# Second attention: q laid out in a zeroed buffer for 128-row score products, with the maxima eleven heads ahead

## The edit

- A transfer from SBUF to SBUF spreads `q_xt` (and `q_xt2`) into `q_pad` (`q_pad2`), where each head has a full 128-partition operand with its own 32 rows filled and the rest zero. Each batch has four transfers for each of the two.
- The four products of a head use all 128 rows, with the zeros in the other heads' places. They are issued as scores, scores, maxima, maxima, not alternately. `fill` is gone.
- `LEAD` goes from 6 to 11, the turn of q and k is three batches ahead and not two, and the loop has one more prologue step. The turn of q with the maxima goes to a bank of `ps_pv`, in slot 6.
- The pads are cleared once: `q_pad` by GpSimd behind the qkv stage, `q_pad2` by VectorE at the start of `attn_b`. GpSimd clears the two maximum rows of `q_x` in each batch. Buffers are placed anew to make room.

```diff
-        LEAD = 6
+        LEAD = 11
         def run_batches(eng, step):
-            for k in range(-2, 2):
+            for k in range(-3, 1):
...
         def attn_b_sp(sp):
...
+            def pad(sp, p, src, dst, copied, padded):
+                sp.wait_ge(copied, 1)
+                sp.sem_inc(copied, -1)
+                for j in range(4):
+                    s = slice(32 * j, 32 * j + 32)
+                    sp.dma_start(dst[s, p % 2, :, j, :, :], src[s, p % 2, :, :, :]).then_inc(padded, 16)
+            def step(sp, k, p):
+                if is_pair(k, 1):
+                    pad(sp, p + 1, q_xt, q_pad, b_qt_copied, b_padded)
+                if at(k, 0):
+                    sp.wait_ge(b_cleared, 1)
+                if is_pair(k):
+                    pad(sp, p, q_xt2, q_pad2, b_qt2_copied, b_padded2)
+                if is_pair(k, 3):
+                    load(sp, k + 3, (p + 3) % 4)
...
         def qkv_pool(pool):
             run_pairs(pool, pair_norm_pool)
+            pool.memset(q_pad[...], 0.0)
...
         def split(pool, p):
+                pool.memset(q_x[:, p, :, :, NX:NX + 2], 0.0)
...
         attn_b_dve
+            dve.memset(q_pad2[...], 0.0)
+            dve.drain().then_inc(b_cleared, 1)
...
             def scores_max(hd, p, half):
-                s = 32 * (hd % 4)
                 i = mm(pe, ps_sim[:, hd % 2, half * 2 * P:half * 2 * P + 2 * P],
-                       q_xt[s:s + NX, p % 2, hd // 4, half, :],
-                       k_xt[s:s + NX, p % 4, hd // 4, :, :].rearrange("p s r -> p (s r)"))
+                       q_pad[:, p % 2, hd // 4, hd % 4, half, :],
+                       k_xt[:, p % 4, hd // 4, :, :].rearrange("p s r -> p (s r)"))
...
-            def fill(hd, p):
-                mm(pe, ps_w[:, hd % 2, :], ident16[:, :],
-                   k_xt[:, p, 0:2, :, :].rearrange("p u s r -> p (u s r)"))
-
             def scores(hd, p, half):
-                s = 32 * (hd % 4)
                 i = mm(pe, ps_w[:, hd % 2, half * 2 * P:half * 2 * P + 2 * P],
-                       k_xt[s:s + NX + 2, p, hd // 4, half, :],
-                       q_xt2[s:s + NX + 2, p % 2, hd // 4, :, :].rearrange("p s r -> p (s r)"))
+                       k_xt[:, p, hd // 4, half, :],
+                       q_pad2[:, p % 2, hd // 4, hd % 4, :, :].rearrange("p s r -> p (s r)"))
...
             def step(pe, k, p):
                 if is_pair(k):
-                    pe.wait_ge(b_qt2_copied, 1)
-                    pe.sem_inc(b_qt2_copied, -1)
+                    pe.wait_ge(b_padded2, 64)
+                    pe.sem_inc(b_padded2, -64)
...
                     if is_pair(k):
                         scores_free(pe)
-                        fill(s, p)
+                        scores(s, p, 0)
+                        scores(s, p, 1)
                     if there:
+                        if hd == 0:
+                            pe.wait_ge(b_padded, 64)
+                            pe.sem_inc(b_padded, -64)
                         scores_max_free(pe)
-                    for half in range(2):
-                        if is_pair(k):
-                            scores(s, p, half)
-                        if there:
-                            scores_max(hd, p + ahead, half)
+                        scores_max(hd, p + ahead, 0)
+                        scores_max(hd, p + ahead, 1)
```

More of the change, by code:

```diff
@@ L39, in build_program @@
         ident = sb("ident", [P, P])
-        wq_rows = sb("wq_rows", [64, 8 * D])
-        keys_t = sb("keys_t", [64, 8 * KEYS])
         LOW_SCALE = 2048.0
@@ L123, in sb_attn, with sb_first @@
             return attn_memory.enter_context(nc.sbuf_tensor(name, shape, dt))
[L125 to L130, removed]
-        rows = sb_attn("rows", [P, 4, 32, 24])
-        ctx_raw = sb_attn("ctx_raw", [P, 4, 2 * P])
+        ctx_raw = sb_attn("ctx_raw", [P, 4, 2 * P])
+        rows = sb_attn("rows", [P, 4, 32, 24])
+        q_pad = sb_attn("q_pad", [P, 2, 4, 4, 2, P], F16)
+        q_pad2 = sb_attn("q_pad2", [P, 2, 4, 4, 2, P], F16)
+        first_memory = ExitStack()
+        def sb_first(name, shape):
+            return first_memory.enter_context(nc.sbuf_tensor(name, shape, F32))
+        qk_a = sb_first("qk_a", [P, 2, 2, 2 * P])
+        v_a = sb_first("v_a", [P, 2, 2, D])
+        masked = sb_first("masked", [P, 2, P])
+        prob = sb_first("prob", [P, 2, P])
+        prob_t = sb_first("prob_t", [P, 2 * P])
+        qkv_sb = sb_first("qkv_sb", [P, 2, 2, 3 * D])
+        first_memory.close()
         prob_b = sb_attn("prob_b", [P, 8, 2, 2 * P])
@@ L137, in build_program @@
         w_full = set_up_memory.enter_context(nc.sbuf_tensor("w_full", [D, W_END], F32))
+        wq_rows = set_up_memory.enter_context(nc.sbuf_tensor("wq_rows", [64, 8 * D], F32))
+        keys_t = set_up_memory.enter_context(nc.sbuf_tensor("keys_t", [64, 8 * KEYS], F32))
         set_up_memory.close()
@@ L149, in build_program @@
         ps_pv = ps("ps_pv", [P, 2, 512])
+        ps_pv16 = ps_pv[:, 1, :].bitcast(F16)
         ps_t = ps_pv[:, 0, :]
@@ L253, in build_program @@
         b_qx_free = sem("b_qx_free")
+        b_cleared = sem("b_cleared")
+        b_padded = sem("b_padded")
+        b_padded2 = sem("b_padded2")
         N_ENG = 4
@@ L461, in attn_a_pool, with qkv_pool @@
             run_pairs(pool, pair_norm_pool)
+        def qkv_pool(pool):
+            run_pairs(pool, pair_norm_pool)
+            pool.memset(q_pad[:, :, :, :, :, :].rearrange("p a u j s r -> p (a u j s r)").bitcast(F32), 0.0)
         def qkv_dve(dve):
@@ L526, in run_batches @@
                 for n in range(4):
-                    step(eng, i * 4 + 2 + n, (2 + n) % 4)
-            for k in range(NB - 2, NB + 1):
+                    step(eng, i * 4 + 1 + n, (1 + n) % 4)
+            for k in range(NB - 3, NB + 1):
                 step(eng, k, k % 4)
@@ L538, in attn_b_sp, with load @@
         def attn_b_sp(sp):
[L539 to L545, removed]
+            def load(sp, k, p):
+                sp.wait_ge(b_rows_free, 1)
+                sp.sem_inc(b_rows_free, -1)
+                sp.dma_start(rows[:, p, :, :],
+                             scratch_row[bass.ts(k, 32)].rearrange("n p e -> p n e")).then_inc(b_rows[p], 16)
+            def pad(sp, p, src, dst, copied, padded):
[13 more added lines that the diff above has]
+                    load(sp, k + 3, (p + 3) % 4)
+            run_batches(sp, step)
         def attn_b_pool(pool):
@@ L635, in step @@
                         max_of(dve, p + ahead, hd)
-                    if s == 1 and is_pair(k, 2):
-                        copy_qt(dve, p + 2)
+                    if s == 15 - LEAD and is_pair(k, 1):
+                        put_max(dve, (p + 1) % 4)
                     if s == 6 and is_pair(k, -1):
                         normalise_ctx(dve)
-                    if s == 15 - LEAD and is_pair(k, 1):
-                        put_max(dve, (p + 1) % 4)
                     if s == 11 and is_pair(k, -1):
                         add_x(dve, k - 1)
+                    if s == 12 and is_pair(k, 3):
+                        copy_qt(dve, p + 3)
+            dve.memset(q_pad2[:, :, :, :, :, :].rearrange("p a u j s r -> p (a u j s r)").bitcast(F32), 0.0)
+            dve.drain().then_inc(b_cleared, 1)
             run_batches(dve, step)
@@ L677, in copy_qt2 @@
                 eng.sem_inc(b_qt2, -1)
-                eng.activation(q_xt2[:, p % 2, :, :, :].rearrange("p u s r -> p (u s r)"), ps_g16[:, 0, :],
+                eng.activation(q_xt2[:, p % 2, :, :, :].rearrange("p u s r -> p (u s r)"), ps_pv16,
                                ACT.Copy).then_inc(b_qt2_copied, 1)
+                eng.drain().then_inc(b_pv_free, 1)
                 eng.drain().then_inc(b_qx_free, 1)
@@ L689, in step @@
                         copy_pv(eng, s // 4 - 2)
-                    if s == 3 and is_pair(k, 2):
-                        copy_kt(eng, (p + 2) % 4)
+                    if s == 7 and is_pair(k, 1):
+                        copy_qt2(eng, p + 1)
                     if s == 9 and is_pair(k, -1):
                         turn_ctx(eng)
-                    if s == 13 and is_pair(k, 1):
-                        copy_qt2(eng, p + 1)
+                    if s == 14 and is_pair(k, 3):
+                        copy_kt(eng, (p + 3) % 4)
             run_batches(eng, step)
@@ L777, in turn_max @@
                 pe.sem_inc(b_max, -1)
-                turn(q_x[:, p, :, :, :], ps_g16[:, 0, :]).then_inc(b_qt2, 1)
+                pe.wait_ge(b_pv_free, 1)
+                pe.sem_inc(b_pv_free, -1)
+                turn(q_x[:, p, :, :, :], ps_pv16).then_inc(b_qt2, 1)
             def step(pe, k, p):
                 if is_pair(k):
-                    pe.wait_ge(b_qt2_copied, 1)
-                    pe.sem_inc(b_qt2_copied, -1)
-                if is_pair(k, -2):
-                    pe.wait_ge(b_added, 1)
-                    pe.sem_inc(b_added, -1)
+                    pe.wait_ge(b_padded2, 64)
```

(21 more changed lines are left out.)

## What the kernel has to compute

```python
x = x + attn_a(layernorm(x)); x = x + ffn(layernorm(x))
x = x + attn_b(layernorm(x)); x = x + ffn(layernorm(x))     # x: 32 batches x 256 tokens x 128, float32

def attn_b(x):                                   # the second attention: 16 heads of 8 dimensions
    qkv = x @ W_qkv.T + b_qkv                    # 32 x 256 x 384
    qkv = qkv.reshape(32, 16, -1, 24)            # 16 heads, 256 rows each
    q, k, v = split(qkv, 3, axis=-1)
    weights = softmax(q @ k.T / sqrt(8))         # 256 x 256 for each head
    context = weights @ v
    context = context.transpose(0, 2, 1, 3).reshape(32, -1, 128)
    return context @ W_out.T + b_out
```

## Where the time went without the edit

| | |
|---|---|
| median of 3 runs | 2852.48 us (2849.79 to 2853.35) |
| profiled execution, its own time | 2855.11 us |
| profiled execution, its span | 2853.3 us, mean granted TensorE clock 0.973 |
| TensorE busy (products) | 2619.6 us, 92% |
| VectorE busy | 2219.5 us, 78% |
| ScalarE busy | 1473.2 us, 52% |
| GpSimd busy | 1659.8 us, 58% |
| `fill` products | 512, mean 397 ns |
| maxima reductions, VectorE | 512, mean 692 ns |
| exponentials, ScalarE | 512, mean 597 ns |

### Profiler output for the unedited kernel

One profiled execution on the slowest core, in us unless ns is written; L12 is line 12 of the kernel. 1 busy time (PEld: TensorE's weight loads), 2 busy tenths in 40 slices (PEclk: granted clock), 3 DMA queues, 4 the chain that ended last, 5 costly groups with the idle time before them and its releaser, 6 DMA issues. The chain is left out here.

```text
span 2853.3 us, 88268 instructions
## 1 busy us (share of the span) xinstructions
PE 2619.6 (92%) x30352; PEld 2053.7 (72%) x30352; DVE 2219.5 (78%) x6507; ACT 1473.2 (52%) x2693; POOL 1659.8 (58%) x2341
## 2 busy tenths in 40 slices
PE   5779999999999997679999999979999999999997
PEld 4659999999999996323333333348999999999996
DVE  5768888888888886846656666638888888888885
ACT  4545555555555552126656656645555555555552
POOL 2247777777778774312212212138777777777774
PEclk9989999999999998959999999989999999999999
DMA  3000000000000001331111111000000000000002
GB/s 121 0 9 20 18 18 18 17 17 17 18 18 18 18 19 32 140 51 24 22 18 23 17 23 20 3 5 20 18 18 18 18 18 18 18 17 17 17 18 75
DMA packets 168707, 72.75 MB, mean 25 GB/s; under 512 B 141360, under 2 KB 150832, under 8 KB 167728
## 3 DMA queue, kind: packets, MB, share of 16 engines
q1 hardware_dynamic: 168624, 71.61, 10.9%
HBM read 21.24 MB, written 16.78 MB: 13 GB/s over the span
## 5 line engine op out<-in xcount | busy, mean ns | idle before, releaser
L258 PE MATMUL ps_g<-diag,onehot 128*128 128x64 f16 x8192 | 522.4, 246 | 24.8 <-PEq L1189 12.3
L602 DVE TENSOR_REDUCE row_max<-ps_sim 128x2 f32<-128x512 f32 x512 | 350.7, 692 | 210.5 <-DVEq L601 206.8
L258 PE MATMUL ps_w<-h_parts,w_high 128*128 128x128 f16 x5120 | 484.7, 219 | 28.4 <-PEq L1165 28.2
L258 PEld LDWEIGHTS ps_g<-diag,onehot 128*128 128x128 f16 x8192 | 476.6, 123 | 47.5 <-issue 45.4
L1091 ACT ACTIVATE act<-ps_w 128x512 f32<-128x512 f32 x640 | 380.4, 595 | 227.1 <-ACTq L1090 226.8
L258 PEld LDWEIGHTS ps_pv<-up_rows,hid 128*128 128x128 f32 x4096 | 476.9, 192 | 24.0 <-issue 6.6
L258 PE MATMUL ps_pv<-up_rows,hid 128*128 128x128 f32 x4096 | 478.5, 275 | 4.6 <-PEq L1199 4.5
L258 PE MATMUL ps_w<-h_parts,w_low 128*128 128x128 f16 x2560 | 456.1, 219 | 0.0
L258 PEld LDWEIGHTS ps_w<-h_parts,w_high 128*128 128x128 f16 x5120 | 393.2, 98 | 61.7 <-issue 50.0
L658 ACT ACTIVATE prob_b<-ps_w 128x512 f32<-128x512 f32 x512 | 302.8, 597 | 234.2 <-ACTq L657 233.0
L921 DVE TENSOR_TENSOR hid<-ps_g,act 128x512 f32<-128x512 f32 x512 | 341.0, 684 | 93.0 <-DVEq L916 93.0
(11 more groups left out here) (131 smaller groups left out, 4919.7 us busy)
## 6 DMA issues: line engine op xcount, KB each, us to landing
diag<-w_parts_t SPq DMA_DIRECT2D x512, 64.0 KB, 2.0
qkv_scratch<-qkv_sb SPq DMA_DIRECT2D x32, 384.0 KB, 2.5
rows<-qkv_scratch SPq DMA_DIRECT2D x32, 384.0 KB, 4.5
x_all<-in_x SPq DMA_DIRECT2D x4, 1024.0 KB, 10.7
out_x<-x_all SPq DMA_DIRECT2D x1, 4096.0 KB, 11.1
w_full<-in_down_t SPq DMA_DIRECT2D x1, 1024.0 KB, 6.2
up_rows<-in_up_rows SPq DMA_DIRECT2D x1, 1024.0 KB, 14.3
wq_rows<-in_wq_rows SPq DMA_DIRECT2D x1, 256.0 KB, 3.7
```

The source lines that it names most:

```text
L258: return pe.matmul(o, l, r, start=start, stop=stop)
L602: dve.tensor_reduce(row_max[:, p % 2, :, hd], ps_sim[:, hd % 2, :].rearrange("p (s r) -> p s r", s=2), AX_X, ALU.max).then_inc(b_smax_free, 1)
```

## A guess before measuring

The prediction took TensorE to bound the second attention. From 2852 us it took 87 for shorter slots and added 15 for waits and 3 once-only, giving 2783; it predicted 2781 us, range 2730 to 2835.

## On the chip

Faster: a run takes 2.9% less time than it did.

| | before | after |
|---|---|---|
| median | 2852.91 us (2849.79 to 2855.8, 4 runs) | 2771.14 us (2769.48 to 2771.95, 4 runs) |
| span of the profiled execution | 2853.3 us | 2767.7 us (its own time 2769.48 us) |
| mean granted clock | 0.973 | 0.981 |
| TensorE busy | 2619.6 us | 2523.7 us |
| VectorE busy | 2219.5 us | 2221.6 us |

The medians lie 81.8 us apart. The ratio, estimated over the fast runs, is 0.9706 (95% interval 0.9684 to 0.9729). The spans of the two traced executions lie 85.6 us apart, since the traced one of the kernel before was 2.2 us slower than its median and that of the changed kernel 1.7 us faster.

What follows compares the result with a forecast made beforehand.

Steps and rivals of the forecast that it cites:

- TensorE as the bound: Second attention: TensorE sets the pace, 94.9 of 100 us busy; after the change 1.02 us a head against VectorE's 0.80.
- The slot: Second attention: without fill and pairing a slot falls from 0.64 to about 0.47 us, saving 87 us over 512 heads.
- Waits: Second attention: with only two banks, TensorE waits for VectorE's reduction in some plain slots, costing 15 us.
- The once-only costs: Longer prologue, first spreading transfers and clearing of the pads cost about 3 us, once.
- The turn with the maxima: Second attention: this turn gets two slots behind the last reduction instead of one, worth little.
- The way it could have ended slower: Second attention: without fill the clock falls to half speed for long stretches, about 2950 us; chance of slower 0.11.

## Afterwards

### Why the prediction held, and which of its terms were off

**Main cause.** The kernel is 81.8 us faster because TensorE, which sets the pace of the second attention, no longer issues a product of 512 columns for each head only to keep its clock up. The four products that remain now use all 128 rows, and with these the granted clock stays at 1.00 (full speed). Without that product but with the old 24-row and 26-row operands the clock fell to 0.57 and the kernel took 2976.9 us. With the product put back into the changed kernel it took 2849.0 us: removing it is worth 77.9 of the 81.8 us. With narrow products and that extra one as before, but the new schedule and the transfers, it took 2845.5 us: the schedule is worth about 8 us, through two long batches told below, and making the products 128 rows wide costs 3.5 us of it again (2845.5 to 2849.0 us).

**TensorE as the bound: right.** It was busy 94.9 of 100 us before at full clock and is busy 92.7 after; VectorE, at 74.8, still has room.

**The slot: nearly right.** The forecast was that the extra product's 0.32 us goes, that giving up the parallel start of two narrow products costs 0.15 us, and that a slot falls from 0.64 to 0.47 us, 87 us in all. The slot is 0.45 us, or 0.53 us in front of the products with v. TensorE's busy time for a batch fell from 18.1 us (0.949 x 19.07) to 15.9 us (0.927 x 17.12), so 2.2 us or 0.14 us a head, where 0.17 was forecast. The Trainium skill, in "TensorE: Matmul & The Clock Gate", section "Why this matters for your kernels", says that small products in different row groups run at the same time, while one of 32 rows alone takes as long as one of 128. The traces agree: in the kernel before such a pair starts together (both at 1704.93 us) and the next pair 0.12 us later, and 128-row products follow each other every 0.11 us.

**Waits: about the size, but the wrong engine.** 15 us (0.03 us a head) were allowed for TensorE waiting until VectorE's reduction sets one of the two banks of `ps_sim` free. TensorE's idle time for a batch went from 0.97 us to 1.25 us, 9 us over 32 batches, and hardly any of it is that wait: between 1280 and 1760 us TensorE stood for such a bank once, for 0.3 us. In each batch it stands 0.68 us for a bank of `ps_w`, which ScalarE's exponential sets free, right behind ScalarE's copy of the turned k (1.02 us), and 0.45 us for ScalarE's copy of the turned context. How much of a batch was already slack was not asked either: the product put back takes 3.5 us of TensorE's time a batch and lengthens the batch by 2.37 us.

**The once-only costs: about their size, but the start came out the other way.** A loss of 3 us was forecast for the longer prologue and the first transfers. From the stage's first product to the first division of a context the kernel before took 59.1 us (61.0 us in a second trace). With the new schedule and the transfers alone it was 62.9 us, 3.8 us more. But in the changed kernel it is 52.2 us. With the 128-row products in place of the narrow ones (and in the new order), the extra one kept, it was 55.1 us, and the clock was at the lower level for 38 us and not for 65 us; leaving out the extra product brought the last 3.0 us. The forecast counted the slots of this first batch, but not what an earlier upper clock gives back.

**Not seen at all: two long batches.** Two of the 28 steady batches before took 27.45 and 25.44 us, 15 us above the rest. In each TensorE stood for 3.6 us while instructions were transferred, and then ran at 0.5 for 14 and 10 us. They return at the same places in a second trace. They are gone with the new schedule even where products and the extra product are as before, and also where only the extra product is left out of the old kernel (28 batches of 23.8 to 24.3 us), so the new schedule isn't needed to lose them. Through them the kernel with the new schedule and the old products took 8 us less than the one before, although its other batches are 0.07 us longer and its start 4 us longer. The Trainium skill, in "Runtime: NRT & Kernel Launch", section "Instruction fetch mechanics", says that a taken branch to instructions outside the fetched pages makes an engine wait for a transfer. That fits the instruction packets in the slices of the two long batches. That the 3.6 us were waits for these packets is not shown by a run of its own, and why the other instruction streams escape it stays open.

**The turn with the maxima: misread.** It was said to get two slots behind the last reduction instead of one. In both programs it stands two slots behind (slots 9 and 11 before, 4 and 6 after). The term was put at next to nothing, and nothing hangs on it.

**The total.** The forecast of 2781 us (its own sum was 2783) was 10 us too high, and is that close because its errors cancel. Of the 85.6 us between the two traced spans its sum had 69 (87 - 15 - 3). The 31 batches behind the first division brought 62 us (28 x 1.95 = 55, and 7 for the last three) where 70 were forecast for them, 8 too few; the start with the first batch gained 8 us where 1 was to be lost, 9 more; the two long batches 15 more, and the time behind the stage 0.6. That these come out near one another is luck: the forecast knew neither of the long batches nor of the shorter start.

**The way it could have ended slower: named, and real, but not for this kernel.** The forecast put 2950 us on a clock that falls once the extra product is gone, and gave no reason why it should hold. It did not fall with 128 rows. With narrow rows it did in each of four kernels, which took 2891 to 3070 us.

The Trainium skill, in "TensorE: Matmul & The Clock Gate", section "What's actually happening", has the clock set by how busy the engine has recently been. Busy time alone doesn't agree with the runs: with score products of 24 and 26 rows one after another TensorE was busy 99.5 of 100 us and stayed at 0.50, with 128 rows it was busy 92.7 us and stayed at 1.00. The measurement decides here: in these kernels the rows of the operands made the difference.

### What to carry to other kernels

Before a product that only keeps the clock up is removed, try the real products as wide as the array, with zero rows if need be: here one took 0.11 us from start to start, a pair of narrow ones 0.12 us, and the wide ones held the clock themselves. Parallel narrow products look like a saving, and are one only as long as something else holds the clock. Measure the distance from batch to batch over the whole stage, not one window, since two odd batches here held 15 us that no mean row shows.

### What the runs showed of the hardware beyond expectation

- A TensorE that is busy 99.5 of 100 us can sit at the lower clock for 891 us on end, if its score products use 24 or 26 rows. With 128 rows, most of them zeros in one operand, the clock stayed up in steady state at 92.7 of 100 us busy.
- Products don't all start in the order of the program. With scores, scores, maxima, maxima issued on narrow rows, the first maximum product started at 1395.39 us, with the first score product (1395.38 us) and ahead of the second (1395.50 us), which stands before it. With scores and maxima in the same rows they went one after another.
- A gap of 3.6 us in TensorE's work cost about twice itself: 14 and 10 us at half clock lay behind it, and the two batches were 8.4 and 6.4 us longer.
- The stretch at the lower clock was shorter with 128-row products: at the start of the stage, on one schedule and with the extra product in both, 38 us at the lower level with 128-row products and 65 us with narrow ones, though the order of the products differs too.
